# ScalarE evicts the ternary product with its bias; the residual is copied to the DRAM buffer beforehand and the product is stored by accumulating DMAs

## The edit

An F block leaves PSUM by ScalarE now, with its bias, into one of four buffers xy, and the job is copied in the next slot between ScalarE's two groups of exponentials. The residual no longer passes through SBUF: from layer norm tile 10 on ScalarE's queue issues 16 DMAs that copy XT to y_dram, 1 MB each, and each F block is stored by a DMA of GpSimd's queue that adds to what y_dram holds. GpSimd waits once for each four of these copies. SyncE's loads of XT in the slots are gone, with their waits on the stores. The f32 copy of the mask is dropped (the bf16 one serves both), and some small tiles are laid over others to make room for the fourth buffer. The diff without the lines of the mask's constant and of the small tiles in use:

```diff
--- before.py
+++ after.py
...
@@ -211,7 +210,7 @@
     for _h, _g, _half in weighed(_s):
         _job(("OV", _h, _g, _half), "a")
     if main_job(_s):
-        _job(main_job(_s), "a" if main_job(_s)[0] == "Q" else "v")
+        _job(main_job(_s), "v" if main_job(_s)[0] == "O" else "a")
     if end_job(_s):
         _job(end_job(_s), "v")
 
...
@@ -324,27 +322,28 @@
         eg = [new(f"eg{k}", T, BF16) for k in range(2)]
         pt = new("pt", NCH * 512, BF16)
         ptb = new("ptb", 12 * 512, BF16)
-        xy = [new(f"xy{k}", 512, F32) for k in range(3)]
+        NXY = 4
+        xy = [new(f"xy{k}", 512, F32) for k in range(NXY)]
         ao = [new(f"ao{k}", 512, BF16) for k in range(2)]
         gd = [new(f"gd{k}", 128, F32) for k in range(2)]
         tern = new("tern", C, BF16)
         ident = new("ident_sb", 128, BF16)
         dirs = new("dirs_sb", 24, BF16)
         maskS = new("maskS_sb", 128, BF16)
-        maskG = new("maskG_sb", 128, F32)
-        hs = new("hs_sb", H, F32)
+        hs = over("hs_sb", H, F32, "gd1")
         hs2 = new("hs2", 2 * H, F32)
         bias = new("bias_sb", NCH, F32)
-        bst = [new(f"bst{k}", 24, F32) for k in range(2)]
-        st = [new(f"st{k}", 8, F32) for k in range(2)]
+        bst = [over(f"bst{k}", 24, F32, "gd0", 96 * k) for k in range(2)]
+        st = [over(f"st{k}", 8, F32, "gd0", 192 + 32 * k) for k in range(2)]
         thr = new("thr", 2, F32)
         qp = new("qp", H * NT, F32)
         nmg = new("nmg", H * NT, F32)
-        tqa = new("tqa", 4, F32)
-        tqb = new("tqb", 4, F32)
+        tqs = new("tqs", 8, F32)
+        tqa, tqb = tqs[:, 0:4], tqs[:, 4:8]
         cm = new("cm", 2 * NT * H, F32)
         sums = [new(f"sums{k}", 8, F32) for k in range(2)]
-        nmx = [new(f"nmx{k}", 1, F32) for k in range(2)]
+        nmx2 = new("nmx2", 2, F32)
+        nmx = [nmx2[:, 0:1], nmx2[:, 1:2]]
 
         wv = over("wv", NCH * 512, BF16, "pt")
         wk = over("wk", NCH * 512, BF16, "es0")
@@ -393,8 +392,8 @@
         d_kp = sem("d_kp")
         d_kpb = [sem(f"d_kpb{k}") for k in range(2)]
         d_qf = sem("d_qf")
-        d_x = [sem(f"d_x{k}") for k in range(3)]
-        d_y = [sem(f"d_y{k}") for k in range(3)]
+        d_pre = [sem(f"d_pre{k}") for k in range(4)]
+        d_y = [sem(f"d_y{k}") for k in range(NXY)]
         d_pt = [sem(f"d_pt{k}") for k in range(4)]
         d_ao = [sem(f"d_ao{k}") for k in range(2)]
         d_aoT = [sem(f"d_aoT{k}") for k in range(H)]
...
@@ -451,14 +450,6 @@
                              ).then_inc(d_xt[tt % 3], 16)
                 if tt % 4 == 3:
                     sp.dma_start(out=cs[tt // 4][:], in_=ap["CS"][tt // 4]).then_inc(d_cs[tt // 4], 16)
-
-            def load_xT(k):
-                _, o, tb = F_LIST[k]
-                if k >= 3:
-                    sp.wait_ge(d_y[k % 3], 16 * (k // 3))
-                sp.dma_start(out=xy[k % 3][:],
-                             in_=ap["XT"][o * 128:(o + 1) * 128, tb * 512:(tb + 1) * 512]
-                             ).then_inc(d_x[k % 3], 16)
 
             def turn_tern(o):
                 if o in STORED:
@@ -473,7 +464,6 @@
 
             sp.wait_ge(p_turn, TURN[("x", NT - 1, 1)] + 1)
             turn_tern(0)
-            load_xT(0)
             sp.wait_ge(d_kp, 16)
             sp.dma_start(out=kpb[0][:], in_=kp_dram[0].partition_broadcast(128)).then_inc(d_kpb[0], 16)
 
@@ -507,9 +497,6 @@
                         sp.wait_ge(v_cm, 2)
                     sp.dma_start(out=kpb[(h + 1) % 2][:], in_=kp_dram[h + 1].partition_broadcast(128)
                                  ).then_inc(d_kpb[(h + 1) % 2], 16)
-                key = main_job(s)
-                if key and key[0] == "F" and F_NO[key] + 1 < len(F_LIST):
-                    load_xT(F_NO[key] + 1)
 
             sp.wait_ge(p_job, JOB[F_LIST[-1]] + 1)
             for h in range(H):
...
@@ -566,9 +553,11 @@
 
             def store_y(k):
                 _, o, tb = F_LIST[k]
+                if tb == 0 and o % 4 == 0:
+                    gp.wait_ge(d_pre[o // 4], 16 * 4)
                 copied(gp, JOB[F_LIST[k]])
                 gp.dma_start(out=y_dram[o * 128:(o + 1) * 128, tb * 512:(tb + 1) * 512],
-                             in_=xy[k % 3][:]).then_inc(d_y[k % 3], 16)
+                             in_=xy[k % NXY][:], accum_op=ALU.add).then_inc(d_y[k % NXY], 16)
 
             for q in range(4):
                 load_wq(0, q)
...
@@ -953,21 +942,12 @@
                 if k >= 1:
                     ve.wait_ge(v_qp, 3 * k)
                 ve.tensor_copy(qp[:, cols], o[:, 0:4]).then_inc(v_qp, 1)
-                ve.scalar_tensor_tensor(tqa[:], o[:, 0:4], -1.0, cmv[:, 0, 4 * tb:4 * tb + 4, h],
+                ve.scalar_tensor_tensor(tqa, o[:, 0:4], -1.0, cmv[:, 0, 4 * tb:4 * tb + 4, h],
                                         ALU.mult, ALU.mult).then_inc(v_qp, 1)
-                ve.scalar_tensor_tensor(tqb[:], o[:, 0:4], -1.0, cmv[:, 1, 4 * tb:4 * tb + 4, h],
+                ve.scalar_tensor_tensor(tqb, o[:, 0:4], -1.0, cmv[:, 1, 4 * tb:4 * tb + 4, h],
                                         ALU.mult, ALU.mult).then_inc(v_job, 1)
                 copied(ve, n)
-                ve.tensor_tensor(nmg[:, cols], tqa[:], tqb[:], ALU.min).then_inc(v_qp, 1)
-
-            def f_copy(key):
-                _, o, tb = key
-                n = JOB[key]
-                k = F_NO[key]
-                ve.wait_ge(d_x[k % 3], 16 * (k // 3 + 1))
-                ve.wait_ge(p_job, n + 1)
-                ve.scalar_tensor_tensor(xy[k % 3][:], jbank(BANK[n]), bias[:, o:o + 1], xy[k % 3][:],
-                                        ALU.add, ALU.add).then_inc(v_job, 1)
+                ve.tensor_tensor(nmg[:, cols], tqa, tqb, ALU.min).then_inc(v_qp, 1)
 
             rope(("q", 0, 0))
             for k in range(2):
@@ -998,14 +978,12 @@
                 if u >= 2:
                     ve.wait_ge(a_eg, u - 1)
                 ve.scalar_tensor_tensor(gd[u % 2][:], kpb[h % 2][:, qt * 128:(qt + 1) * 128],
-                                        qp[:, u:u + 1], maskG[:], ALU.mult, ALU.add).then_inc(v_gd, 1)
+                                        qp[:, u:u + 1], maskS[:], ALU.mult, ALU.add).then_inc(v_gd, 1)
 
             diagonal(0)
             for s in range(NSLOT):
                 u = s - 1
                 join = 0 <= u < NU
-                if s >= 1 and main_job(s - 1) and main_job(s - 1)[0] == "F":
-                    f_copy(main_job(s - 1))
                 if s >= 1 and end_job(s - 1):
                     qp_copy(end_job(s - 1))
                 if join:
...
@@ -1082,6 +1060,8 @@
                     ac.wait_ge(v_q, 5 * TNO[o] - 4)
                 ac.activation(ternh[TERN_HOME[o]][:], wfh[WF_HOME[o]][:], AF.Abs, accum_out=thr[:, 0:1]).then_inc(a_abs, 1)
 
+            PRE_AT = {10: (0,), 11: (1,), 12: (2,), 13: (3,), 14: (4,), 15: (5, 6), 16: (7, 8, 9),
+                      17: (10, 11, 12, 13, 14, 15)}
             for tt in range(NT + 2):
                 if tt < NT:
                     t = st[tt % 2]
@@ -1095,6 +1075,9 @@
                                   scale=t[:, 4:5]).then_inc(a_norm, 1)
                 if 1 <= tt <= NT:
                     turn_x(tt - 1)
+                for o in PRE_AT.get(tt, ()):
+                    ac.dma_start(out=y_dram[o * 128:(o + 1) * 128, :], in_=ap["XT"][o * 128:(o + 1) * 128, :]
+                                 ).then_inc(d_pre[o // 4], 16)
                 if tt in (7, 10, 14, 16):
                     row_sum({7: 2, 10: 4, 14: 6, 16: 0}[tt])
                 if 5 <= tt <= NT:
@@ -1121,6 +1104,17 @@
                 if m >= 1:
                     ac.wait_ge(d_ao[half], 16 * m)
                 ac.copy(ao[half][:], jbank(BANK[n])).then_inc(a_job, 1)
+
+            def f_copy(key):
+                _, o, tb = key
+                n = JOB[key]
+                k = F_NO[key]
+                if k >= NXY:
+                    ac.wait_ge(d_y[k % NXY], 16 * (k // NXY))
+                ac.wait_ge(p_job, n + 1)
+                if k < NXY:
+                    ac.wait_ge(v_q, 5 * len(EARLY))
+                ac.activation(xy[k % NXY][:], jbank(BANK[n]), AF.Identity, bias=bias[:, o:o + 1]).then_inc(a_job, 1)
 
             for s in range(NSLOT):
                 if s < NU:
@@ -1139,18 +1133,20 @@
                 if s >= 1 and main_job(s - 1) and main_job(s - 1)[0] == "Q":
                     _, qh, tb, half = main_job(s - 1)
                     pair_copy(("q", qh, tb), half)
+                if s >= 1 and main_job(s - 1) and main_job(s - 1)[0] == "F":
+                    f_copy(main_job(s - 1))
                 if s < NU:
                     if s >= 3:
                         ac.wait_ge(d_pt[(s - 3) % 4], 16 * ((s - 3) // 4 + 1))
                     ac.wait_ge(v_mx, s + 1)
                     b0 = s_banks(s)[0] * 512
                     if is_wide(s):
-                        ac.activation(es[s % 3][:, 0:1024], ps_s[:, 0:1024], AF.Exp, bias=nmx[s % 2][:],
```

(21 more changed lines are left out.)

## The computation

```python
xn = layernorm(x)                                    # x: (8, 2048, 2048) f32
q, k, v = xn @ Wq, xn @ Wk, xn @ Wv                  # 8 query heads, 2 key/value heads, width 256; rope on q, k
out = softmax(causal(q @ k.T / 16)) @ v
qp, kp = q[..., :3] @ dirs, k[..., :3] @ dirs        # one direction per head
geo_out = softmax(causal(qp[:, None] * kp[None, :])) @ v
out = out + head_scales * (geo_out - out)
attn = out @ Wo
thr = 0.7 * mean(abs(weight), axis=-1)               # per row of weight (2048, 2048)
ffn = xn @ where(weight > thr, 1, where(weight < -thr, -1, 0)).T + bias
result = x + attn + ffn
```

## The kernel as it stood

| what | value |
|---|---|
| time, median of 3 runs | 1201.38 us (1196.83 to 1203.33) |
| the profiled execution, its own time | 1195.47 us |
| span of its slowest core (core 5) | 1193.9 us; the 8 cores 1176.4 to 1193.9 us |
| busy | TensorE 90%, VectorE 63%, ScalarE 45%, GpSimd 13% |
| chain that ended last | PE 69%, DVE 11%, issue 8%, DMA 8%, ACT 2%; of the DMA's share pt<-es 2%, xt<-X 2%, y_dram<-xy 2% |
| DMA traffic of the core | 194.36 MB, mean 163 GB/s |
| L969, VectorE, xy<-ps,bias,xy | 64 times, 746 ns each |
| L1123, ScalarE, a copy of a bank of 128x512 to ao | 64 times, 576 to 582 ns each |
| DMA xt<-X, 1024 KB | 16 times, 7.1 us from issue to landing |
| DMA xy<-XT and y_dram<-xy, 256 KB | 64 times each, 4.9 and 5.0 us from issue to landing |

### Profiler output for the unedited kernel

How to read it: one execution, slowest core, us unless ns; L and a number is a source line. 1 busy time by engine, 2 the same in 40 slices (tenths; PEclk the granted TensorE clock), 3 DMA queues, 4 the chain that set the end, 5 groups by cost and what they waited for, 6 DMA issues and landing times.

```text
span 1193.9 us, 18560 instructions; the slowest of 8 cores (1176.4 to 1193.9 us)
## 1 busy us (share of the span) xinstructions
PE 1069.4 (90%) x5416; PEld 504.6 (42%) x5416; DVE 750.8 (63%) x1557; ACT 541.2 (45%) x1110; POOL 160.6 (13%) x295
## 2 busy tenths in 40 slices
PE   0599997899999989999999989998987499999996
PEld 0354543444444444444444434443433144444442
DVE  0567768679879768778778769778867502221111
ACT  0455432467567467567567466556646400000000
POOL 2000000111211111111111111110111003111111
PEclk9999999989999999999999999999988799999998
DMA  9966342676967967967989896973794598965551
GB/s 171 249 211 214 113 116 90 105 149 149 186 144 151 154 135 150 188 148 141 187 165 166 171 176 111 185 189 92 160 198 110 129 327 181 269 194 163 158 147 71
DMA packets 229698, 194.36 MB, mean 163 GB/s; under 512 B 184664, under 2 KB 184792, under 8 KB 227552
## 3 DMA queue, kind: packets, MB, share of 16 engines
q1 hardware_dynamic: 202144, 108.18, 44.2%
q0 software_dynamic: 27456, 84.99, 28.1%
HBM read 125.45 MB, written 44.60 MB: 142 GB/s over the span
## 4 chain that ended last, share of the span: by engine, by line
PE 69%; DVE 11%; issue 8%; DMA 8%; ACT 2%; DVEq 0%; SPq 0%; ACTq 0%; POOLq 0%; POOL 0%
PE ps_j L684 13%; PE ps_t L684 12%; PE ps_s L811 9%; PE ps_t L788 5%; PE ps_s L770 5%; PE ps_j L811 5%; PE ps_t L811 5%; PE ps_s L771 4%; PE ps_s L684 3%; PE ps_j L788 3%; DVE nmx L1026 3%; PE ps_s L670 3%; DMA pt<-es 2%; DMA xt<-X 2%; DMA y_dram<-xy 2%
## 5 line engine op out<-in xcount | busy, mean ns | idle before, releaser
L1026 DVE TENSOR_REDUCE nmx<-ps_s 128x1 f32<-128x128 f32 (+15 forms) x128 | 164.9, 1288 | 69.6 <-PE ps_s L773 69.5
L1135 ACT ACTIVATE eg<-kpb,nmg,qp 128x128 bf16<-128x128 bf16 (+14 forms) x120 | 148.7, 1239 | 44.5 <-DVE es L1040 42.9
L770 PE MATMUL ps_s<-kT,qT 128*128 128x512 bf16 (+2 forms) x320 | 115.5, 361 | 32.9 <-ACT es L1148 31.0
L684 PE MATMUL ps_t<-xnT,qf 128*128 128x512 bf16 x512 | 118.0, 384 | 5.7 <-DMA qf<-tern 5.7
L684 PE MATMUL ps_j<-xnT,qf 128*128 128x512 bf16 x512 | 115.7, 379 | 0.0
L771 PE MATMUL ps_s<-kT,qT 128*128 128x512 bf16 (+2 forms) x320 | 112.4, 363 | 0.0
L684 PE MATMUL ps_j<-xnT,wq 128*128 128x512 bf16 x480 | 112.0, 388 | 0.0
L684 PE MATMUL ps_t<-xnT,wq 128*128 128x512 bf16 x480 | 111.1, 385 | 0.0
L1148 ACT ACTIVATE es<-ps_s,nmx 128x1024 bf16<-128x1024 f32 x64 | 71.3, 1114 | 84.0 <-DVE nmx L1026 84.0
L1040 DVE TENSOR_TENSOR es<-es,eg 128x128 bf16<-128x128 bf16 (+15 forms) x128 | 92.9, 726 | 14.0 <-DVE es L1037 0.9
L1153 ACT ACTIVATE es<-ps_s,nmx 128x128 bf16<-128x128 f32 (+3 forms) x64 | 47.3, 740 | 118.6 <-DVE nmx L1026 90.5
(11 more groups left out here) (182 smaller groups left out, 1682.4 us busy)
## 6 DMA issues: line engine op xcount, KB each, us to landing
xt<-X SPq DMA_DIRECT2D x16, 1024.0 KB, 7.1
xy<-XT SPq DMA_DIRECT2D x64, 256.0 KB, 4.9
y_dram<-xy POOLq DMA_DIRECT2D x64, 256.0 KB, 5.0
yb<-y_dram SPq DMA_DIRECT2D x64, 256.0 KB, 6.2
OUTT<-yb POOLq DMA_DIRECT2D x64, 256.0 KB, 4.3
wf<-WF POOLq DMA_DIRECT2D x26, 512.0 KB, 7.5
wq<-WQ POOLq DMA_DIRECT2D x32, 256.0 KB, 7.6
ao_dram<-ao POOLq DMA_DIRECT2D x64, 128.0 KB, 3.9
```

What stands on the lines that cost most here:

```text
L684: m = pe.matmul(o, weight(c), xnT[:, x:x + 512], start=c == 0, stop=c == NCH - 1)
L770: pe.matmul(o, q0, kT[:, k0:k0 + w], start=True, stop=False)
L1026: ve.reduce_max(nmx[s % 2][:], ps_s[:, b0:b0 + (s % NT + 1) * 128], AX.X, negate=True).then_inc(v_mx, 1)
L1135: ac.activation(e[:, 0:kl - 128], kpb[h % 2][:, 0:kl - 128], AF.Exp, bias=nmg[:, s:s + 1], scale=qp[:, s:s + 1], accum_out=sm[:, 3:4])
```

## A guess before measuring

The prediction took TensorE as close to full in the head slots (188 of 200 us between 600 and 800 us), the rest being waits in two chains. It summed 1201 - 10 - 9 + 5 + 1 = 1188 us, range 1168 to 1209 us.

## Measured

The edit cost 5.7% of the run time.

The changed kernel takes 1268.65 us (median, 1264.28 to 1387.53) where the one before takes 1199.11 us in the runs beside it: ratio 1.057, 95% interval 1.052 to 1.061. It is slower by 5.7%, where 1188 us was forecast.

What follows compares the result with a forecast made beforehand.

Steps and rivals of the forecast that it cites:

- their removal gives 10 + 9 us: Head slots: no residual reload behind a store in SyncE's queue, 10 us; no VectorE addition before the maximum, 9 us.
- The copies cost 5 us: Start of the heads: the last of 16 copies of 1 MB share DMA engines with the first transposes, plus 5 us.
- An empty share of the DMA engines is room: From 120 to 240 us: DMA engines 0.36 and 0.47 busy, leaving some 70 us free for copies wanting up to 114.
- The accumulating stores leave the traffic as it is, plus 1 us: Heads: accumulating stores read their destination but the residual's loads are gone, so traffic stays about as it is; plus 1 us.
- The strongest way to the other side: Heads: copies and accumulating stores slow transposes, each head's weight groups wait 3 us longer, about 1212 us; chance of slower 0.16.

## Looking back

### Why the prediction was wrong

The forecast was 1188 us, faster by about 1%; the change made the kernel slower by 5.7%, 1199.11 to 1268.65 us. Ratios are again to the kernel before, on the same chip. The main cause is the 16 copies of the residual from DRAM to DRAM: with 15 of them dropped the kernel took 1214.05 us, a ratio of 1.007 instead of 1.057, so they cost 5.0%, 60 us. The second cause is the accumulation in the 64 stores: with plain stores that kernel took 1184.08 us, 30 us less, on the same chip. What is left, ScalarE's eviction, no reload of the residual, one more buffer, is a gain of 1.9%, 23 us. By these, 1199 - 23 + 30 + 60 = 1266 us. Each of these kernels differs from the next by one of the three, so that the sum must come out; it is no check of the shares. The two kernels with one copy also store to 1 MB instead of 16, which can shift a few us between the first two causes.

Point by point:

- **The slots (128, one for each head and block of queries) are held back by SyncE's wait for a store and by VectorE's addition ahead of the maximum; their removal gives 10 + 9 us.** About right in sum: with both gone, one copy and plain stores, the ratio is 0.981 (0.973 to 0.989), 23 us, by the interval 14 to 33. VectorE's share of the chain that ended last fell from 11% to 6%. How much each of the two gives was not tried.
- **The copies cost 5 us.** Wrong, and the failing step is this term. The forecast's own sum had them want up to 114 us of DMA time, with some 70 us free from 120 to 240 us. The remaining 44 us were set down as an overlap with the first transposes and priced at 5. The copies' packets took 92 us of all 16 engines, so the estimate of their work was on the high side; what it missed is who waits. The engines serve more than transposes in that time: four loads of 512 KB of the ternary weight landed after 70 us instead of 6, ScalarE waited 21.0 and then 51.2 us for blocks of it, with the eviction of k behind in its program, and TensorE 48.4 us for that k. The first maximum of the scores came at 264.8 us instead of 209.2. With one copy it came at 207.8 us. Whether it also comes back with all copies in place and ScalarE's row sum of the weight moved behind the eviction of k was not tried.
- **An empty share of the DMA engines is room.** It is so only if what runs beside it may be late. From 120 to 180 us the share was 0.36, but what made it up was on the path. With twelve copies moved into the slots the first maximum was back at 213.4 us, and the time was 1276.0 us: there, single transposes of the weights took 10 to 22 us on the chain beside a copy, where 4.6 us was the median.
- **The accumulating stores leave the traffic as it is, plus 1 us.** Wrong, a second step that failed, by 30 us instead of 1: the count was of bytes, and the engines' time is another thing. With the same 84.99 MB in GpSimd's queue, its packets took 473 us of 16 engines with accumulation and 349 without, 1.9 us of all engines for each store of 256 KB. An accumulating store moved in 128 packets of 2 KB, a plain one in 64 of 4 KB; whether the pieces or the addition cost the time was not tried. The load that the change removes gave back less: SyncE's queue went from 528 to 492 us with 64 loads of the same size gone, 0.6 us each, and to 478 us, 0.8 us each, where the stores were plain too. The transposes, at an engine share of 0.93, paid for it: from 300 to 900 us ScalarE's waits for pt<-es, transposed weights, added up to 49 us with accumulation and 25 us without, and the slots lasted 754.0 us and 721.3 us.
- **The strongest way to the other side, 1212 us by slower transposes.** The mechanism was right for the stores (30 us), and copies put into the slots did hold up transposes there. But in the changed kernel the copies cost the start of the heads, which was not in it and was twice as much.

Large packets were a suspect of their own: each of a copy's 16 pieces was one packet of 64 KB, and the 256 such packets took 5.7 us on average. In pieces of 8 KB on all 16 engines at the same places the ratio was 1.040 instead of 1.057, so they are about a third of the copies' cost at the start, with a wide margin (0.7 to 2.7% would fit the intervals); the last loads of the weight landed after 39 to 46 us instead of 70. The Trainium skill, page "DMA: Bandwidth & Descriptors", section "SWDGE vs HWDGE vs iDMA", says that an engine changes between queues only at packet boundaries, in turn; that agrees with the loads landing sooner beside smaller pieces, while the copies themselves ended no sooner. The rest stayed, and in the slots small pieces changed nothing that can be seen (1.063 against 1.056). It is not a fixed time of the engines for these bytes: a packet of 8 KB took 0.31 us where a copy ran as if on two engines and 0.62 us where it ran on all 16, each time on all eight cores. What slows it there, the memory or something before it, stays open.

### What to carry to other kernels

Before traffic is moved into a stretch with idle DMA engines, list what else is in flight there and who waits for it: each load, store and transpose is late by what is queued beside it, and an engine that waits for one in program order passes that on. The surplus of work over room is not the delay: here it was 44 us by the forecast's sum and 22 us by the 92 us that the copies' packets took, and the heads started 56 us later, because a load issued 70 us before the end of the burst landed at that end. Price a DMA by the time its packets take, not by its bytes: here an accumulating store cost 1.9 us of all 16 engines more than a plain one of the same 256 KB, two to three times what a removed load gave back.

### What the runs showed of the hardware

- A copy whose outermost dimension was 4 ran at 102 GB/s with a DMA share of 0.2, one with 2 at 52 to 55 GB/s with 0.1, and the issue of each then held ScalarE's queue for 10 and 19 us in the median; kernels with such copies took 1325 and 1443 us, where pieces of 8 KB with an outermost dimension of 64 gave 1254 us. The Trainium skill, page "DMA: Bandwidth & Descriptors", section "Rules for kernel authors", says that the slowest dimension of the access pattern sets on how many engines a DMA runs; the runs agree.
- An accumulating store of 256 KB from SBUF to DRAM moved in 128 packets of 2 KB where a plain one moved in 64 of 4 KB, took GpSimd 873 ns to issue instead of 549 ns, and landed after 6.3 instead of 3.5 us.
- Copies from DRAM to DRAM took 92 us of all 16 engines for 16.78 MB in the changed kernel (pieces of 64 KB) and 79 us in pieces of 8 KB, but only 43 and 40 us where their outermost dimension was 4 and 2: a piece of 8 KB took 0.31 us with 2 and 0.62 us with 64. All eight cores copied in each case.
